# Key sums of batch 0 on GpSimd, first taps on ScalarE, and a separate count for the first loads

### What is the reference?

```python
xn = x * rsqrt(mean(x * x) + 1e-6) * rms_w        # x is layer-normed first
V = xn @ Wv.T + bv;  K = (xn @ Wk.T + bk).reshape(b, s, 512, 2)
vc = causal depthwise conv over 4 tokens of V     # conv_w, conv_b
u = silu(vc + conv_b)
# small heads of u give per token A11, A12, beta and the scales sel_B, sel_C
Kh = K * sel_B
def step(S, (a11, a12, beta, k, v)):              # a scan over tokens
    Sr = rotate(S, a11, a12)
    return Sr + beta * (v - sum(k * Sr)) * k
y = sum(Q * S);  y = groupnorm(y) * silu(z) + D * u
x = x + layernorm(x_normed + y @ out_W.T)
x = x + layernorm(top-2-of-8 experts, gelu, weighted)
```

### What does the change do?

The transfers of the identity and of the table of columns count on first_loaded; ScalarE, VectorE and TensorE wait for that before the normed x, and for the other seven constants later. The fixed steps of ScalarE come after the values of batch 0. In both batches ScalarE writes each value twice, once scaled by the last coefficient with a folded bias (tapb) into the accumulator, and VectorE's first taps are gone. In pass 1 of batch 0 keys are rotated two positions ahead and GpSimd adds the two parts from key 3 on.

```diff
@@ sync
-            load(ident[:], ident_d[:])
-            load(col[:], cols[:])
+            sp.dma_start(ident[:], ident_d[:]).then_inc(first_loaded, 16)
+            sp.dma_start(col[:], cols[:]).then_inc(first_loaded, 16)
@@ tensor
             def head_projections(b):
+                pe.wait_ge(consts_loaded, 16 * 7)
...
                     if i > 0:
                         token_u(b, i, L - 1 - i)
-                        key(b, i)
-                        if b == 0:
-                            update(i - 1)
+                        if b > 0:
+                            key(b, i)
+                        else:
+                            if i == 1:
+                                key(b, 1)
+                                update(0)
+                            if i + 1 < L:
+                                key(b, i + 1)
+                            if i >= 2:
+                                update(i - 1)
...
-            pe.wait_ge(consts_loaded, 16 * 9)
+            pe.wait_ge(first_loaded, 16 * 2)
@@ scalar
                     act.wait_ge(v_ready, b * NV + i + 1)
+                    if b == 0 and i == 0:
+                        act.wait_ge(tap_ready, 1)
+                    af(uT3[:, g, n * 512:(n + 1) * 512], ps[:, i % 4, :], ACT.Identity,
+                       scale=col[:, C_CW + 4 * g + 3:C_CW + 4 * g + 4], bias=tapb[:, g:g + 1])
                     af(vbuf[g][:, 3 + 4 * n:7 + 4 * n, :],
...
+                if b == 0:
+                    act.wait_ge(consts_loaded, 16 * 7)
+                    fixed_steps()
                 key_bias(b, 0)
...
-            act.wait_ge(consts_loaded, 16 * 9)
             act.wait_ge(const_ready, 1)
-            fixed_steps()
+            act.wait_ge(first_loaded, 16 * 2)
@@ gpsimd
+            R = wshare[:, 0:2048].rearrange("p (a i n) -> p a i n", a=2, i=2)
...
                     nc.gpsimd.tensor_tensor(PSt[:, :, 2], PSt[:, :, 2], Z, ALU.add).then_inc(sum_ready, 1)
+                    if b == 0 and i + 2 < L:
+                        pool.wait_ge(kq_used, i + 3)
+                        if i + 2 >= KR1:
+                            pool.wait_ge(k_stored[(i + 2) % KR1], k_stored_count(b, i + 2 - KR1))
+                        nc.gpsimd.tensor_tensor(k1(i + 2), R[:, :, 0], R[:, :, 1], ALU.add).then_inc(k_ready, 1)
@@ vector
-                dve.wait_ge(consts_loaded, 16 * 9)
+                dve.wait_ge(first_loaded, 16 * 2)
...
                 link(stt(nb1, mv[:, :, 0], -1.0, rs1, MUL, MUL))
+                if b == 0:
+                    link(tt(tapb, col[:, C_CW + 3:C_CW + 16:4], col[:, C_BV:C_BV + 4], MUL))
+                    tt(tapb, tapb, col[:, C_CB:C_CB + 4], ADD).then_inc(tap_ready, 1)
 
             def convolution(b):
-
+                dve.wait_ge(consts_loaded, 16 * 7)
...
-                    after(mark(v.tensor_copy(vbuf[g][:, 0:3, 1:P], vbuf[g][:, L:L + 3, 0:P - 1])))
-                    t = mark(tsc(acc(0, g), vbuf[g][:, 3:7, :], coeff(g, 3), col[:, C_CB + g:C_CB + g + 1], MUL, ADD))
+                    t = mark(v.tensor_copy(vbuf[g][:, 0:3, 1:P], vbuf[g][:, L:L + 3, 0:P - 1]))
...
-                    done = [mark(tsc(acc(n, g), vbuf[g][:, 3 + 4 * n:7 + 4 * n, :], coeff(g, 3),
-                                     col[:, C_CB + g:C_CB + g + 1], MUL, ADD)) for g in range(KI)]
+                    done = [n_chain[0]] * KI
...
                     tt(X, M, kb, MUL).then_inc(x_ready, 1)
+                    if b == 0 and i == 1:
+                        rotate(2, 0)
+                        rotate(2, 1)
+                        rotated(2)
...
                     if b == 0 and more:
-                        rotate(i + 1, 0)
-                        rotate(i + 1, 1)
-                        rotated(i + 1)
+                        if i + 2 < L:
+                            rotate(i + 2, 0)
+                            rotate(i + 2, 1)
```

More of the change, by code:

```diff
@@ L134, in build @@
         gsb = small[:, 332:340].rearrange("p (g s) -> p g s", s=2)
+        tapb = small[:, 340:344]
         pooled = small[:, 372:374]
@@ L190, in build @@
         conv_done = sem("conv_done")
+        tap_ready = sem("tap_ready")
         u_ready = sem("u_ready")
@@ L241, in build @@
         out_ready = sem("out_ready")
+        first_loaded = sem("first_loaded")
         consts_loaded = sem("consts_loaded")
```

### Where does the old version spend its time?

How to read it: one execution, slowest core, us unless ns; L and a number is a source line. 1 busy time by engine, 2 the same in 40 slices (tenths; PEclk the granted TensorE clock), 3 DMA queues, 4 the chain that set the end, 5 groups by cost and what they waited for, 6 DMA issues and landing times. The chain is left out here.

```text
span 1589.2 us, 12623 instructions
## 1 busy us (share of the span) xinstructions
PE 1275.8 (80%) x4244; PEld 747.0 (47%) x4244; DVE 1231.9 (78%) x1980; ACT 425.5 (27%) x645; POOL 142.9 (9%) x64
## 2 busy tenths in 40 slices
PE   2980777733988769498599999899988695999997
PEld 1540333322545446245366666565544363666664
DVE  4799999998999976869989999977999866330111
ACT  2443101000001133453533232230011343432332
POOL 0000112110212200000001111101212100000000
PEclk9995899976999889789799999999999897999999
DMA  4000011010211121300023222303111100623221
GB/s 159 1 7 0 40 53 44 36 53 0 93 53 40 40 111 54 113 0 7 14 95 97 98 94 67 106 33 126 53 53 40 53 1 6 217 75 124 80 80 66
DMA packets 52112, 98.69 MB, mean 62 GB/s; under 512 B 4689, under 2 KB 40018, under 8 KB 50898
## 3 DMA queue, kind: packets, MB, share of 16 engines
q1 hardware_dynamic: 52050, 97.91, 17.5%
HBM read 75.87 MB, written 22.02 MB: 62 GB/s over the span
## 5 line engine op out<-in xcount | busy, mean ns | idle before, releaser
L635 PE MATMUL ps<-kz 128*128 128x256 f32 x1024 | 243.8, 381 | 14.2 <-ACT kz L836 12.5
L621 PE MATMUL ps<-kz 128*128 128x512 f32 x512 | 245.4, 603 | 6.2 <-DVE coef L1026 4.1
L635 PEld LDWEIGHTS ps<-kz 128*128 128x128 f32 x1024 | 195.2, 191 | 96.8 <-issue 60.7
L527 PE MATMUL ps<-wshare,uT 128*128 128x512 f32 x512 | 230.1, 603 | 0.0
L836 ACT ACTIVATE kz<-ps,small 128x512 f32<-128x512 f32 x128 | 87.6, 686 | 303.5 <-PE ps L621 303.2
L458 PE MATMUL ps<-wshare,xnT 128*128 128x512 f32 x256 | 119.1, 609 | 56.1 <-ACT ps L699 56.1
L527 PEld LDWEIGHTS ps<-wshare,uT 128*128 128x128 f32 x512 | 96.7, 194 | 110.4 <-issue 110.4
L621 PEld LDWEIGHTS ps<-kz 128*128 128x128 f32 x512 | 99.2, 194 | 84.6 <-issue 74.5
L890 POOL TENSOR_TENSOR work<-work 128x1024 f32<-128x1024 f32 x28 | 66.8, 2387 | 710.9 <-DVE work L1313 412.4
L768 ACT ACTIVATE kz<-ps 128x512 f32<-128x512 f32 x32 | 19.1, 597 | 358.2 <-PE ps L512 358.2
L1573 DVE TENSOR_TENSOR kz<-ps,b_s 128x256 f32<-128x256 f32 x16 | 6.3, 413 | 135.9 <-PE ps L635 135.9
(11 more groups left out here) (263 smaller groups left out, 1933.1 us busy)
## 6 DMA issues: line engine op xcount, KB each, us to landing
kz<-in_w SPq DMA_DIRECT2D x128, 256.0 KB, 3.0
kap_d<-kz SPq DMA_DIRECT2D x26, 512.0 KB, 2.7
kz<-kap_d SPq DMA_DIRECT2D x26, 512.0 KB, 3.2
uT<-in_x SPq DMA_DIRECT2D x8, 512.0 KB, 5.4
wshare<-in_wq SPq DMA_DIRECT2D x2, 2048.0 KB, 7.8
kz<-in_x SPq DMA_DIRECT2D x2, 2048.0 KB, 7.9
coef<-in_x SPq DMA_DIRECT2D x2, 2048.0 KB, 7.8
wshare<-in_wk SPq DMA_DIRECT2D x2, 1024.0 KB, 11.2
```

The lines of the kernel that those rows point to most:

```text
L527: t = mm(ps[:, 2 * (j % 2) + c, :], uT3[:, k, j * P:(j + 1) * P], wq_s[:, k, c, :], start=(k == 0), stop=(k == KI - 1))
L621: t = mm(ps[:, 4 + i % 2, :], w1_r[r][:, k, (f % 2) * P:(f % 2 + 1) * P], x2T[:, k, n * 512:(n + 1) * 512], start=(k == 0), stop=(k == KM ...
L635: t = mm(ps[:, 6 + q // 2, (q % 2) * DM:(q % 2 + 1) * DM], hbuf(i)[:, q * P:(q + 1) * P], w2_r[r][:, f % 2, :], start=(f == 0 and q % 2 == ...
```

### How fast was the old version?

| what | before |
|---|---|
| median of 3 runs | 1590.58 us (1589.28 to 1590.63) |
| the profiled execution: its time, span | 1591.3 us, 1589.2 us |
| PE busy | 1275.8 us (80%) |
| DVE busy | 1231.9 us (78%) |
| ACT busy | 425.5 us (27%) |
| POOL busy | 142.9 us (9%) |
| POOL L890, its sum in pass 1, mean of one | 2387 ns |
| VectorE busy from 185 to 205 us (pass 1 of batch 0) | 19.53 us, granted clock 1.00 |
| one step there, from one L1326 (191.16 us) to the next (202.40 us) | 11.24 us |
| TensorE busy in the same stretch | 14.65 us |
| granted clock over the span | 0.922 |

### What happened to the run time?

Run time went down by 2.2%.

The changed kernel takes 1555.62 us (median of 4 runs, 1553.0 to 1557.06) against 1589.93 us before (4 runs, 1588.99 to 1590.63): 34.3 us less, a ratio of 0.9783 with a 95% interval of 0.9766 to 0.98. The profiled execution has a span of 1554.1 us where the kernel before had 1589.2, 35.1 us less.

The account below looks back on a forecast made before the run. The prediction took VectorE or its wait to set the end in each of three places: 13.5 + 6.5 + 16 = 36 us saved, nearly all on the path, giving 1554.5 us, range 1548 to 1562.

Parts of the forecast that it names:

- the three terms: Start 13.5 us, the convolutions of both batches 6.5 us, pass 1 of batch 0 16 us: 36 us saved.
- Start: Kernel start: VectorE idles 14.03 us for ScalarE's root behind the wait for all nine constants; 13.5 us less.
- the root can come about 0.5 us after the sums: Kernel start: with x, identity and columns counted apart, ScalarE's root follows VectorE's sums of x by about 0.5 us.
- Fixed steps moved behind the values: Batch 0 convolution: moved into ScalarE's idle time, they delay one silu group there, about 1 us more.
- First taps: Convolution: four first taps (1.91 us) leave three blocks in two batches, 11 us; counted 3 us in batch 0, 3.5 in batch 1.
- the give-back: Convolution: first later block starts 0.7 us later, second may wait 1 us for last values; late silu about 1 us in batch 0.
- the later start of the first later block: Convolution: with two ScalarE activations of 0.69 us per value, the first later block starts 0.7 us later.
- Pass 1: Pass 1 of batch 0: VectorE-bound steps lose the key sums to GpSimd; 16 us less.
- the 1.33 us counted: Pass 1 of batch 0: VectorE's sum of keys and the gap around it, 197.02 to 198.35 us, per step.
- thirteen sums leave, 17 us: Pass 1 of batch 0: thirteen key sums of 1.33 us leave VectorE, 17 us saved.
- all stretches at the lower clock: Pass 1 of batch 0: stretches at a lower clock may cost 1 us.
- The other side: Pass 1: TensorE limits at low clock, steps some 15 us, 13 steps cost 49 us; about 1620 us; slower 0.01.

Follow-up runs that it names:

- the loads' part alone: Kernel before, with only x, identity and columns counted apart and ScalarE's fixed steps behind the values: 1577.48 us, ratio 0.9928.

### Why was the prediction right?

It forecast 1554.5 us, within 1548 to 1562, and 1555.62 us was measured. The main cause of the 34.3 us is the one it named: where the change acts the end was set by VectorE, or by VectorE's one long wait, and the change took work or waiting from those places: 12.3 us at the start, 3.2 and 5.2 us up to the heads of the two batches, 14.0 us in pass 1. Put alone into the kernel before, at 1590.2 us in those runs, the key sums on GpSimd gave 14.9 us (1575.32 us), the separate count for the first loads 12.7 us (1577.48 us), and the first taps on ScalarE 11.1 us (1579.07 us). That it is the engine and not the new order of rotation was shown by putting the sums back on VectorE with everything else kept: 1569.75 us, 14.1 us above the changed kernel. That the forecast of the whole came within 1.2 us is partly luck: the three terms missed by -1.2, +1.9 and -2.0 us, and these misses nearly cancel.

- **Start, forecast 13.5 us, was 12.3.** The step mis-sized is "the root can come about 0.5 us after the sums". VectorE waited 1.81 us, for ScalarE loaded the root's table (1.28 us) after the wait for the sums. The kernel before had this load on its path too, behind the fixed steps, inside VectorE's wait of 14.03 us; the forecast left it out. Its row in the timeline before:

```profile
23.54 1.28 ACT L683 ACT_TABLE_LOAD   x1
```

  With one small root put ahead of the waits the reciprocal came at 11.71 instead of 12.98 us, and the wait was 0.53 us. The Trainium skill, page "ScalarE: Activation LUTs", section "Step-by-step: what each stage is for", says that the compiler puts the load right before the activation that needs it; the trace agrees, with the load at 11.28 and the root at 12.57 us.
- **Fixed steps moved behind the values, forecast about 1 us lost in batch 0.** Right in the full change: the second silu came late and a head projection with it, VectorE waited 0.70 us. Moved one silu group later, the wait was gone and the stretch went from 46.03 to 45.22 us. With VectorE's taps still in place (the loads' part alone) it cost nothing.
- **First taps, forecast 3 and 3.5 us, were 3.2 and 5.2** (from the first reciprocal to the heads of each batch). The mechanism was right: three groups of four taps left VectorE in each batch. In batch 1 the give-back was put too high: the wait for the last values was 0.44 us and not 1, and the later start of the first later block, 0.7 us in the forecast, did not show there: it begins 17.2 us after the first copy in both kernels, and that copy came 19.49 us after the first reciprocal, against 19.75 before. In batch 0 the stretch up to the first copy did lose 0.96 us. The activation with two columns (scale and bias) took 0.78 us, not the 0.69 us assumed, and still fitted. The Trainium skill, page "ScalarE: Activation LUTs", section "What ACT_TABLE_LOAD costs", counts about 93 ns for each operand that is a column; the trace agrees, 0.78 against 0.68 us.
- **Pass 1, forecast 16 us, was 14.0.** The step, from 11.24 to 9.72 us, was even better than the 1.33 us counted: 1.52 us in each of 12 steps, 18.2 us. The step mis-sized is "thirteen sums leave, 17 us", which took the new order to be free and every one of the thirteen sums to save time. The first step has to rotate two keys and wait 1.20 us for a product: 14.62 us instead of 11.25, 3.4 us lost. The last but one has no key left to rotate, so VectorE stands 4.34 us before TensorE's update; this step took 11.88 us, 0.6 us more than before:

```profile
297.20 6.52 PE L471 MATMUL ps<-work,nident 128*128 128x512 f32 x8 [5.58 <-DVE work L1353]
...
303.76 2.29 DVE L1336 TENSOR_TENSOR work<-ps,kz 128x2048 f32<-128x2048 f32 x1 [4.34 <-PE ps L471]
```

  (The timeline of the changed kernel, TensorE and VectorE.) This update took 6.52 us where others took 3.70: TensorE had idled 5.58 us before it, and its granted clock was 0.50 (its lower level, 1.2 GHz) from 296.1 to 302.9 us. At 3.70 us it would have ended 2.8 us sooner, an estimate from these rows; the forecast had put 1 us for all stretches at the lower clock.
- **The other side, TensorE as the limit of pass 1 at the low clock, came in that one step alone.** In the stretch of pass 1 the granted clock was 0.93 before (176 to 333 us) and 0.98 after (160.6 to 303.8 us; 1.00 up to 296 us): TensorE was at its upper level (2.4 GHz) more of the time, not less. Its gap before the update was 0.43 us instead of 1.95; that the shorter gaps are the reason is argued, not shown. Before the change the update at 293.58 us, with a granted clock of 0.50 from 294.1 to 297.5 us, took 5.40 us, and its step stayed at 11.24 us, since VectorE still had a key to rotate:

```profile
293.58 5.40 PE L467 MATMUL ps<-work,nident 128*128 128x512 f32 x8 [1.94 <-DVE work L1326]
```

- **Adding up.** The three parts alone give 38.7 us in time and together 34.3 us. In spans it is 39.7 and 35.1, a gap of 4.6 us, and the traces place most of it: the stretch from pass 1's end to batch 1's first copy, which none of the parts touches but for the first values of batch 1, was shorter by 2.2, 2.5 and 1.6 us in the three single kernels, 6.3 in all, and by 1.1 us in the full change. So part of what each part alone seems to give is not its own. Two waits in it were longest in the kernel before, and nearly anything that moved the code shortened them: VectorE's first wait for the query product (3.4 us before, 2.3 us with the loads' part alone, 2.0 us in the full change), and a wait of 1.2 us for ScalarE near the end of pass 2, which none of the changed kernels has. Against that, in the output stage VectorE waited 5.0 us for a sum of TensorE in the full change and 4.9 us with the key sums alone, where it waited 3.4 us before and with the loads' part alone; the granted clock over that stage was 0.83, 0.83, 0.87 and 0.87. So the longer wait goes with a lower clock of TensorE; what moves the clock there is not shown.

### What carries over to other kernels?

When an operation leaves the limiting engine, the saving of one step is read well from starts in the timeline (with its gap, 1.52 us for an operation of 1.23 us), but the first and last steps of the loop have to be written out too: running ahead by one more position cost 4.0 of 18.2 us here. When a wait at the start goes, list what stands between the new releaser and the next work: a table load of 1.28 us came to light, and one small activation ahead of the wait hides it. When work moves to GpSimd, look at what VectorE reads beside it: the sums moved here ran beside reads of PSUM, which was free, and the rows below show a place where it was not. Parts measured alone should be compared by their timelines as well as their times, since their times summed to 38.7 us where the whole gave 34.3.

### What was not expected of the hardware?

- GpSimd's second sum did not slow VectorE in pass 1 of batch 0: beside it VectorE's state multiply took 2.28 us (2.29 before), and beside GpSimd's own old sum the product took 1.22 us (1.22 before). In these overlaps VectorE read one operand from PSUM. GpSimd needs 2.36 us for what VectorE does in 1.23.
- Where both of VectorE's operands lay in SBUF, the two engines held each other up in the rows below. The forecast did not weigh this. At the end of pass 1 of batch 1, in the timeline after:

```profile
973.02 1.22 DVE L1347 TENSOR_TENSOR work<-work 128x1024 f32<-128x1024 f32 x1
973.12 3.33 POOL L908 TENSOR_TENSOR work<-work 128x1024 f32<-128x1024 f32 x1 [10.64 <-DVE work L1336]
974.28 4.32 DVE L1355 TENSOR_TENSOR work<-work,kz 128x2048 f32<-128x2048 f32 x1
```

  GpSimd's sum took 3.33 us instead of 2.36, and VectorE's product 4.32 us, where the 15 others at that line, with no GpSimd operation beside them, took 2.28 to 2.29. The kernel before has the same product at 4.32 us. The Trainium skill, page "GPSIMD Engine Reference", section "8. Key points", warns of contention where a VectorE instruction has two SBUF inputs; the trace agrees, 4.32 against 2.29 us.
- The same code behind pass 1, scan to the start of batch 1, took 333.45 us before the change and 1.0 to 2.5 us less in each of the seven kernels that differ from it. A difference of a microsecond or two in a single stretch of such a kernel is no proof of a mechanism.
